# Seven products on quadrants for two feed-forward layers, and attention in pairs of steps

### What is the reference?

```python
xn = layernorm(x)                                  # x: 8 x 2048 x 1024, f32
# attention: 16 heads of 64, rotary embedding on q and k
q, k, v = split(xn @ in_proj_w.T)                  # 1024 -> 3 x 1024
mask = (pos_q - pos_k >= 0) & (pos_q - pos_k < 250)
s = softmax(where(mask, q k^T / 8, min)) @ v @ out_proj_w.T
# feed-forward, weights +1 or -1 from booleans (k0: 2048x4096, k1: 4096x4096, k2: 4096x1024)
h = s0 * concat(xn, -xn) @ sign(k0)
h = s1 * (2 * relu(h)) @ sign(k1)
h = s2 * (2 * relu(h)) @ sign(k2)
out = x + s * silu(h)
```

### What does the change do?

The second layer is made by seven products on quadrants in place of eight: its 4096x4096 weights and the 4096x512 activations of a block are cut into 2x2 quadrants. A group makes 256 features of each half of the outputs, for both halves (256 rows each) of a block. Each product is 32 matmuls of 256 columns, and there are 56 products in a block. VectorE forms the sums of activations (`h1_sums`) and combines the products (`combine`); ScalarE applies relu. Three products use a quadrant of the weights as it is, the other four use sums or differences of quadrants. Block 0 makes these from the raw bytes (`wsum` on VectorE, `t_cast` on ScalarE) and stores them to memory, and the later blocks load them ready-made.

The third layer is made so in blocks 1 to 3, with 14 runs of 16 matmuls of 512 columns each; in block 0 it stays plain, and the sums of its weights are made beside it. Attention works by pairs of tiles: scores go to four banks, and one DMA transposes the probabilities of a pair; the products with v follow once per four tiles. The rows of blocks 1 to 3 are transposed by DMA too. The bf16 attention weights are cast on ScalarE in block 0, stored, and loaded as bf16 later. At the start the mask is not waited for by the first layer norm, the epsilon comes from a memset, and TensorE runs matmuls on zeros while it waits. The difference of the halves of k0 is formed by three 32-bit operations in place of one on bytes.

```diff
...
+F1_ORDER = [1, 6, 2, 7, 5, 4, 3]
+F2_ORDER = [1, 2, 5, 6, 7, 4, 3]
+QUAD = dict(a11=0, a21=1, a12=2, a22=3, s2=4, s3=5, s4=6)
+LEFT = {1: "a11", 2: "a12", 3: "s4", 4: "a22", 5: "a21", 6: "s2", 7: "s3"}
+BANK = {1: 0, 2: 0, 6: 1, 7: 1, 4: 1, 5: 2, 3: 2}
+RAW = {1: 0, 2: 2, 3: 3}
...
+GROUP_ORDER = "f f q f k f v".split()
...
+            def prob_transpose(b, s):
+                c, h = divmod(s, 2)
+                e.wait_ge(v_p, 32 * b + 2 * s + 2)
+                if 8 * b + c >= 2:
+                    e.wait_ge(p_av, 8 * b + c - 1)
+                dst = PT[c % 2][:, h * 1536:(h + 1) * 1536].rearrange("p (n t) -> p n t", n=12)
+                e.dma_start_transpose(dst, Pb[s % 2][:]).then_inc(s_pt[c % 2][h], 16)
...
+            e.dma_start(xb0[0][:], dx.ap()[0:128, :]).then_inc(s_x0[0], 16)
+            e.dma_start(ident[:], dident.ap()).then_inc(s_ident, 16)
+            for t in range(1, 4):
+                e.dma_start(xb0[t][:], dx.ap()[t * 128:(t + 1) * 128, :]).then_inc(s_x0[t], 16)
+            for g in range(4):
+                load(("a", g), dk0a.ap()[g])
+                load(("b", g), dk0b.ap()[g])
+                if g == 0:
+                    e.dma_start(mask[:], dmask.ap()).then_inc(s_mask, 16)
+                    e.dma_start(cosb[:], dcos.ap()[:, 0:512]).then_inc(s_tab, 16)
...
+            def load_p(b, kind, j):
+                t = wp_tile(kind, j)
+                if kind == "qk":
+                    if j >= 2:
+                        e.wait_ge(p_qk, 16 * b + 2 * (j - 2) + 2)
+                    else:
+                        e.wait_ge(p_op, 8 * b)
+                else:
+                    e.wait_ge(p_v, 8 * b + 4) if j >= 2 else e.wait_ge(p_op, 8 * b)
...
+                e.dma_start(ringP[t][:].bitcast(BF16), dwb.ap()[wp_row(kind, j)]).then_inc(s_P[t], 16)
...
+            for b in range(1, NB):
+                for kind, j in WP_ORDER:
+                    load_p(b, kind, j)
...
+                for n in range(8):
+                    if b + 1 < NB:
+                        store_out(b, n)
+                    if n < 4:
+                        load_ob(b, n + 4)
...
+            def product(b, g, m):
...
+                bk = BANK[m]
+                if m in (1, 6, 5):
+                    wait_bank(bk)
...
+                if m == 2:
+                    e.wait_ge(a_s1, w_no + 1)
+                elif m == 7:
+                    e.wait_ge(d_s2, w_no + 1)
+                elif m == 4:
+                    e.wait_ge(d_s3, w_no + 1)
+                elif m == 3:
+                    e.wait_ge(d_c22, w_no + 1)
+                w = w[:].bitcast(F8)
+                a = quad(h1, LEFT[m])
+                fresh = m in (1, 6, 5)
+                for fc in range(2):
+                    for kc in range(16):
+                        col = (fc * 16 + kc) * 128
+                        ins = e.matmul(ps[bk][:, fc * 256:fc * 256 + 256], w[:, col:col + 128],
+                                       a[:, kc * 256:kc * 256 + 256],
+                                       start=fresh and fc == 0 and kc == 0, stop=fc == 1 and kc == 15,
+                                       skip_group_check=True)
+                ins.then_inc(p_w, 1)
...
+            def product2(b, c, m):
+                w_no = wg2(b, c)
+                bk = 3 * c + BANK[m]
...
+                for kc in range(16):
...
+                    w = ring_tile(key)[:].bitcast(F8)
+                    ins = e.matmul(ps[bk][:], a[:, kc * 256 + c * 128:kc * 256 + c * 128 + 128],
+                                   w[:, kc % 8 * 512:kc % 8 * 512 + 512], start=fresh and kc == 0, stop=kc == 15,
+                                   skip_group_check=True)
+                ins.then_inc(p_w, 1)
...
+                for t in range(56):
+                    g, pos = divmod(t, 7)
+                    if t % 3 == 0 and t // 3 < 16:
...
+                        scores(b, t // 3)
+                    if t % 6 == 3 and t >= 9:
+                        attend(b, (t - 9) // 6)
+                    product(b, g, F1_ORDER[pos])
...
+            def t_cast(g, which, half):
+                cols = slice(half * 2048, half * 2048 + 2048)
+                if which == 2:
+                    t, s, bias = x2_tile(g), a_t2, -5.0
+                    e.wait_ge(v_x4, g + 1)
+                elif which == 3:
+                    t, s, bias = x3_tile(g), a_t3, -4.0
+                    e.wait_ge(v_x2, g + 1)
+                else:
+                    t, s, bias = ring_tile(("r", g, 2)), a_t4, -4.0
+                    e.wait_ge(v_x4, g + 1)
+                e.activation(t[:, cols].bitcast(F8), t[:, cols], AF.Copy, bias=bias, scale=2.0,
+                             saturate=False).then_inc(s, 1)
...
+            def diff(dst, plus, minus, done):
+
+                mark(e.tensor_tensor(dst, plus, minus, op=ALU.bitwise_xor))
+                settle()
+                mark(e.scalar_tensor_tensor(dst, minus, 1, dst, op0=ALU.logical_shift_left, op1=ALU.bitwise_or))
+                settle()
+                e.tensor_scalar(dst, dst, 6, None, op0=ALU.logical_shift_left).then_inc(done, 1)
...
+            def wsum(g, q):
+                r = [ring_tile(("r", g, qi)) for qi in range(4)]
+                x3, x2, y = x3_tile(g), x2_tile(g), y_tile(g)
+                if q == 1:
+                    ring_wait(e, ("r", g, 3))
+                    ring_wait(e, ("r", g, 1))
...
+                    mark(e.tensor_scalar(x3[:].bitcast(U32), r[3][:].bitcast(U32), 0x02020202, None,
+                                         op0=ALU.bitwise_or))
+                    settle()
+                    e.tensor_tensor(x3[:].bitcast(U16), x3[:].bitcast(U16), r[1][:].bitcast(U16),
+                                    op=ALU.subtract).then_inc(v_x3, 1)
+                elif q == 2:
+                    ring_wait(e, ("r", g, 0))
...
+                    e.wait_ge(v_x3, g + 1)
+                    e.tensor_tensor(x2[:].bitcast(U16), x3[:].bitcast(U16), r[0][:].bitcast(U16),
+                                    op=ALU.add).then_inc(v_x2, 1)
+                elif q == 3:
+                    ring_wait(e, ("r", g, 2))
...
+                    signs(y[:].bitcast(U32), r[2][:].bitcast(U32), v_raw)
+                    e.wait_ge(v_raw, 3 * g + 1)
+                    mark(e.tensor_scalar(r[2][:].bitcast(U32), r[2][:].bitcast(U32), 0x04040404, None,
+                                         op0=ALU.bitwise_or))
+                    settle()
+                    e.wait_ge(v_x2, g + 1)
+                    e.tensor_tensor(r[2][:].bitcast(U16), r[2][:].bitcast(U16), x2[:].bitcast(U16),
+                                    op=ALU.subtract).then_inc(v_x4, 1)
+                elif q == 4:
+                    diff(r[1][:].bitcast(U32), r[1][:].bitcast(U32), r[0][:].bitcast(U32), v_t1)
+                elif q == 5:
+                    e.wait_ge(v_t1, g + 1)
+                    signs(r[0][:].bitcast(U32), r[0][:].bitcast(U32), v_raw)
+                elif q == 6:
+                    signs(r[3][:].bitcast(U32), r[3][:].bitcast(U32), v_raw)
+
...
+            def h1_sums(b, g):
+                cols = slice(g * 512, (g + 1) * 512)
+                a11, a21, a12, a22, t2, t3, t4 = [quad(h1, n)[:, cols]
+                                                  for n in ("a11", "a21", "a12", "a22", "s2", "s3", "s4")]
...
+                mark(e.tensor_sub(t3, a11, a21))
+                settle()
+                mark(e.tensor_add(a21, a21, a22))
+                settle()
+                mark(e.tensor_sub(t2, a21, a11))
+                settle()
+                e.tensor_sub(t4, a12, t2).then_inc(v_h1, 1)
...
+            def combine(b, w_no, m, bk, done):
+                par = w_no % 2
+                e.wait_ge(p_w, done)
+                if m == 6:
+                    e.wait_ge(a_s1, w_no + 1)
+                    if w_no >= 2:
+                        e.wait_ge(a_r12, w_no - 1)
+                    e.tensor_add(s2[par][:], s1[par][:], ps[bk + 1][:]).then_inc(d_s2, 1)
+                elif m == 7:
+                    if w_no >= 2:
+                        e.wait_ge(a_r22, w_no - 1)
+                    e.tensor_add(s3[par][:], s1[par][:], ps[bk + 1][:]).then_inc(d_s3, 1)
+                elif m == 5:
+                    e.wait_ge(d_s3, w_no + 1)
+                    e.tensor_add(s3[par][:], s3[par][:], ps[bk + 2][:]).then_inc(d_c22, 1)
+                elif m == 4:
+                    e.tensor_add(s1[par][:], s1[par][:], ps[bk + 1][:]).then_inc(d_c21, 1)
+                elif m == 3:
+                    e.tensor_add(s2[par][:], s2[par][:], ps[bk + 2][:]).then_inc(d_c12, 1)
...
+                for t in range(56):
+                    g, pos = divmod(t, 7)
+                    if t:
+                        pg, pm = (t - 1) // 7, F1_ORDER[(t - 1) % 7]
+                        if pm in (6, 7, 5, 4, 3):
+                            combine(b, wg(b, pg), pm, 0, f1_done(b, pg, pm))
+                    s, r = divmod(t, 3)
```

(299 more changed lines are left out.)

1261 lines of the change are left out of this document (741 added, 520 removed).

### What does the profiler show before the change?

How to read it: one execution, slowest core, us unless ns; L and a number is a source line. 1 busy time by engine, 2 the same in 40 slices (tenths; PEclk the granted TensorE clock), 3 DMA queues, 4 the chain that set the end, 5 groups by cost and what they waited for, 6 DMA issues and landing times.

```text
span 1743.7 us, 25413 instructions; the slowest of 8 cores (1740.3 to 1743.7 us)
## 1 busy us (share of the span) xinstructions
PE 1696.1 (97%) x9088; PEld 772.4 (44%) x9088; DVE 592.0 (34%) x1518; ACT 508.8 (29%) x1048; POOL 51.9 (3%) x100
## 2 busy tenths in 40 slices
PE   1999999999999999999999999999999999999998
PEld 0444444444444444444444444444444444444443
DVE  2872233331244332332134433333214442232312
ACT  1223333331123333332122343333202233333311
POOL 0000000000001000000000100000000010000000
PEclk9999999999999999999999999999999999999999
DMA  7776222222855322222365622222256552222212
GB/s 162 191 164 177 85 74 83 65 71 64 194 106 115 103 85 73 75 71 62 115 158 103 144 83 64 74 84 61 73 133 141 103 125 67 63 72 61 73 49 73
DMA packets 50490, 171.75 MB, mean 99 GB/s; under 512 B 6208, under 2 KB 6336, under 8 KB 50368
## 3 DMA queue, kind: packets, MB, share of 16 engines
q1 hardware_dynamic: 38592, 128.17, 23.6%
q0 software_dynamic: 11776, 41.95, 13.9%
HBM read 191.07 MB, written 12.58 MB: 117 GB/s over the span
## 4 chain that ended last, share of the span: by engine, by line
PE 97%; DMA 1%; ACT 0%; SPq 0%; issue 0%; DVE 0%; ACTq 0%; DVEq 0%
PE ps L467 52%; PE ps L483 13%; PE ps L418 13%; PE ps L444 6%; PE ps L431 3%; PE ps L395 3%; PE ps L363 2%; PE ps L378 2%; PE ps L348 2%; DMA mask<-c_mask 1%; PE ps L333 0%; ACT v L564 0%; SPq L250 0%; SPq L243 0%; DVE xr L610 0%
## 5 line engine op out<-in xcount | busy, mean ns | idle before, releaser
L467 PE MATMUL ps<-h,ringF 128*128 128x512 f16 x4096 | 948.8, 380 | 0.0
L467 PEld LDWEIGHTS ps<-h,ringF 128*128 128x128 fp8e4 x4096 | 389.5, 98 | 452.6 <-issue 18.6
L684 DVE CUSTOM_DVE_ANT_0 T<-ps,mask 128x384 f32<-128x384 f32 (+2 forms) x256 | 126.4, 530 | 640.3 <-PE ps L348 640.3
L520 ACT ACTIVATE h<-ps,sg 128x512 f16<-128x512 f32 x128 | 88.0, 688 | 614.3 <-PE ps L467 614.3
L418 PE MATMUL ps<-xn,ringF 128*128 128x512 f16 x1024 | 230.1, 379 | 0.0
L483 PE MATMUL ps<-ringF,h 128*128 128x512 fp8e4 x1024 | 224.4, 379 | 0.0
L531 ACT ACTIVATE P<-T,mng 128x384 f16<-128x384 f32 (+2 forms) x256 | 150.3, 588 | 31.5 <-DVE mng L684 30.7
L559 ACT ACTIVATE h<-ps,sg 128x512 f16<-128x512 f32 x128 | 88.0, 687 | 237.0 <-PE ps L418 237.0
L418 PEld LDWEIGHTS ps<-xn,ringF 128*128 128x128 fp8e4 x1024 | 100.2, 98 | 120.8
L483 PEld LDWEIGHTS ps<-ringF,h 128*128 128x128 f16 x1024 | 99.5, 98 | 119.7
L624 DVE TENSOR_SCALAR ringF<-ringF 128x1024 uint32<-128x1024 uint32 x160 | 109.6, 691 | 85.4 <-DMA ringF<-k 85.4
(11 more groups left out here) (42 smaller groups left out, 666.8 us busy)
## 6 DMA issues: line engine op xcount, KB each, us to landing
ringF<-k SPq DMA_DIRECT2D x160, 512.0 KB, 3.7
ringP<-wp POOLq DMA_DIRECT2D x64, 512.0 KB, 7.3
ringF<-w0s SPq DMA_DIRECT2D x24, 512.0 KB, 8.2
xb<-x SPq DMA_DIRECT2D x16, 512.0 KB, 5.2
ob<-x POOLq DMA_DIRECT2D x32, 256.0 KB, 10.8
out<-ob SPq DMA_DIRECT2D x32, 256.0 KB, 5.0
ringF<-k0a SPq DMA_DIRECT2D x8, 512.0 KB, 5.9
ringF<-k0b SPq DMA_DIRECT2D x8, 512.0 KB, 7.7
```

The costliest lines, as they stand in the source:

```text
L467: ins = e.matmul(ps[bk][:], w[:, kc * 128:(kc + 1) * 128], h1[:, kc * 512:(kc + 1) * 512], start=kc == 0, stop=kc == 31)
L520: e.activation(h2[:, m * 512:(m + 1) * 512], ps[m % 3][:], AF.Relu, scale=sg[:, 1:2]).then_inc(a_main, 1)
L684: e.tensor_tensor_reduce(Tb[n % 2][:, hh * 384 + f:hh * 384 + 384], ps[4 + hh][:, f:384], mask[:, f:384], scale=-0.125, scalar=3.0e38, op0 ...
```

### How fast was the old version?

| what | value |
| --- | --- |
| time, median of 3 runs | 1745.83 us (1745.48 to 1746.07) |
| span of the profiled execution | 1743.7 us (cores: 1740.3 to 1743.7) |
| TensorE busy | 1696.1 us, 97% of the span, 9088 matmuls |
| weight loads of TensorE busy | 772.4 us (44%) |
| VectorE busy | 592.0 us (34%) |
| ScalarE busy | 508.8 us (29%) |
| GpSimd busy | 51.9 us (3%) |
| chain that ended last, by engine | PE 97%, DMA 1% |
| chain, by line | L467 52%, L483 13%, L418 13%, L444 6% |
| bytes moved | 171.75 MB, mean 99 GB/s |

### What did the forecast say?

TensorE bounds the kernel throughout; gains of 180 us (second layer), 21 (third layer), 5 (row transposes) and 8 (start) come to 1532 us; stalls of 30, 18 and 10 us make 1590 us, 1550 to 1645 in 8 of 10 cases.

### Faster or slower?

The edit saved 8.1% of the run time.

The changed kernel takes 1604.54 us (median), the kernel before 1745.48 us in the same runs: a ratio of 0.9195, 95% interval 0.9182 to 0.9208, 141 us faster. The forecast was 1590 us, with a range of 1550 to 1645 us.

What follows compares the result with a forecast made beforehand.

Steps and rivals of the forecast that it cites:

- second layer with attention and row transposes, blocks 1 to 3: Second layer and attention: 45 us less in each block; row transposes going to DMA give 5 us.
- the same, block 0 (gain less stalls): Second layer and attention in block 0: 45 us less as in each block, against 30 us of stalls.
- third layer: Blocks 1 to 3: 32 of 256 matmuls fewer in each, 21 us; long activation sums ahead of it cost 10 us.
- A matmul of 256 columns takes 108 ns, since weight loads keep up at 128 columns: TensorE: half the 216 ns of 512 columns; 128-column matmuls with own weights ran about 53 ns apart.
- The main term: Second layer with attention: 256 us a block become 211 us, 45 us less in each, 180 us in all.
- The block boundary: Three boundaries between blocks: weight loads now queue behind the last stores, costing 18 us.
- The stalls of block 0: Second layer in block 0: VectorE's weight sums and combining and ScalarE's casts, tight against TensorE, cost 30 us.
- the rival in which sums and products wait for each other in turn: Block 0's stage doubles and later combining misses 168 products by 1 us each: about 1940 us; chance of slower 0.04.
- VectorE was not as tight in block 0 as forecast: Per group in block 0: about 13 us of weight sums beside 13 us of combining and attention, against TensorE's 26 us.
- The long activation sums ahead of the third layer: Ahead of the third layer: stalls for long activation sums, costing 10 us.
- The start: Kernel start: ScalarE's first work waited 31.24 us for the mask; an earlier start is worth about 8 us.

### Why was the prediction right, and where its terms were off?

The main cause of the 141 us is that the second layer's seven products stream 7/8 of the columns on an engine that paces the stage. With one product of each group made a second time, so that TensorE streams eight again, and nothing else changed, the kernel took 1702.0 us in place of 1603.0: 99 us. The transposes of the probabilities by DMA, put alone into the kernel before, gave 40 us (1744.78 to 1705.04). In the traces 98 and 38 us of these stand in the stage of the second layer, which shrank by 146 us; the 10 us that are left, the row transposes by DMA and the work in pairs of tiles among them, were taken apart by no run. The third layer by seven products (18 us), the start (14) and the losses in phase A (37) make up the difference to the total; the first two were measured by stage alone.

The forecast was 1590 us, faster with a chance of 0.95; the time was 1604.54 us. The mechanism was right: an engine that paces the stage streams fewer columns, and part of the gain is lost in block 0 and at block boundaries. The total came out 15 us off by some luck, since the terms miss by 36 us on one side and 21 on the other. The terms, as differences to the time before (us):

| term | forecast | traces |
| --- | --- | --- |
| second layer with attention and row transposes, blocks 1 to 3 | -140 | -123 |
| the same, block 0 (gain less stalls) | -15 | -23 |
| phase A, block 0 | 0 | +10 |
| block boundaries (phase A, blocks 1 to 3) | +18 | +27 |
| third layer | -11 | -18 |
| start | -8 | -14 |

- "A matmul of 256 columns takes 108 ns, since weight loads keep up at 128 columns" held. In the changed kernel 128 matmuls of 256 columns in a row took 14.15 us, and with the last one's 0.27 us off that is 109 ns each. The page "TensorE: Matmul & The Clock Gate" of the Trainium skill gives, under "Back-to-back issue gap", N/2.4 + 2.5 ns for N columns as the isolated gap of a matmul, from which 109.2 ns is an estimate; the trace agrees, in a stream with a weight load before every matmul.
- The main term was 17 us too large. The second layer's stage, put at 211 us a block, was measured at 213.4 to 218.3 us in blocks 1 to 3, 13 us over in the three. Among them are TensorE's waits for transposed tiles (3.5 us), for the signs of weights (2.5) and behind sums of activations (4.6). The other 4 are in the stage before, put at 773 us and measured at 769.5.
- The block boundary, put at 6 us each, cost half as much again. It was the mechanism forecast, weight loads queued behind the last stores: with the loads put ahead of the stores the kernel took 1576.5 us, 28 us less. But the price was 9 us each (97.9 us of phase A became 106.2 to 107.3): a wait of 6.6 us, and then matmuls at the lower clock, eight in 3.56 us in place of 1.89.
- The stalls of block 0 were forecast at 30 us, from weight sums on VectorE and casts on ScalarE that leave no room beside TensorE in each group. In that stage they came to 18 us (228.9 against 211), and otherwise than forecast: 8.4 us are the sums of the first group, made with nothing beside them to hide them, the same on all eight cores, and 6.5 a wait for a transposed tile, which was 7.1 and 6.7 us on two other cores and under 2 us or missing on the other five. For VectorE's combining TensorE waited 1.6 us in all, so the rival in which sums and products wait for each other in turn (1940 us) did not come about.
- Another 10 us were lost in phase A of block 0 and 4.5 in its third layer, for which the forecast had no term; that block 0 lost 33 us in all and not 30 is no hit. Those in phase A come from a cast on ScalarE that waits for the store of the tile it is to overwrite; without these stores the phase took 100.2 us in place of 110.4.
- VectorE was not as tight in block 0 as forecast. The passes of one group add up to 10.3 us and not 13 (three 16-bit sums of 1.22 us, two 32-bit operations on two sources of 1.22 us, six on one source of 0.69 us), since a 16-bit sum of 2048 elements took 1225 ns, 0.60 ns an element, and not the 1.08 ns of the byte operation that the estimate went by. The Trainium skill's "VectorE: DVE Perf Modes" states under "Mode 2×_1P" that operations on adjacent, aligned 16-bit elements give two results a cycle; the trace agrees, with 0.60 against 1.08 ns. Over that stage VectorE was busy for 160 of 229 us.
- The long activation sums ahead of the third layer, put at 10 us, cost 4.6 us: three waits of 1.53 us for a conversion of signs that stands on VectorE behind three sums of 3584 columns, 2.03 us each. These waits lie in the second layer's stage; so in the table the third layer has -18 us, where its 21 us of columns came in full and 4.5 us were lost in block 0.
- The start gave 14 us and not 8: the first projection came at 28.8 us in place of 42.6.

The rival to this account, that other engines pace the stage and the columns saved are lost in their waits, would have left the doubled product nearly free. It cost 26.8 us in block 1, where its 256 matmuls make 28, and 79 of 84 us in blocks 1 to 3.

### What carries over to other kernels?

Where TensorE is busy for 97% and the matmuls are already back to back, fewer columns are time, even at half the width of a matmul, as long as shorter matmuls in the same trace show that weight loads keep up. A change that large moves the losses to where a prefetch used to be free: look for loads that stand behind a store in one queue, and price each such wait with the slow matmuls that follow it. A total that doesn't move can hide two effects of 10 us each, so an experiment is read by stages.

### What did the runs show of the hardware?

- After 6.6 us without work, the granted clock stood at the lower of its two levels, 1.2 GHz (0.51 over the 3.5 us that follow): the first matmuls of 512 columns followed each other 0.43 us apart (weight loads at 837.39, 837.82 and 838.25 us), twice the 0.216 us of the rest. In the chain the first eight took 3.57, 3.56 and 3.57 us at the three boundaries and the next eight 2.54, 1.73 and 2.81, in place of 1.73 each. That is 7.4 us in all, over a quarter of the 27 us that the boundaries cost.
- The transposing DMAs issue many small packets: 121312 under 512 B, against 6208 before, and 108608 in the kernel before with these transposes of the probabilities alone, which waited 0.5 us for them in all. In the changed kernel they landed after 5.1 us in the median. The slowest, 16.9 us, made TensorE wait 6.5 us; it was in block 0, where the stores of the made weights use the same DMA engines, while in blocks 1 to 3 none took over 7.2 us. Whether those stores made it slow was not tested.
